# Later high parts for the fourth query weights, and turned keys one group earlier, in an eight-core paged attention kernel

## What was changed

Cached keys of group 3 now come turned through DRAM as well. The round trip (store, then load back, of 1.25 MiB in place of 1 MiB) moves on SyncE's queue from behind the fourth group's weights (`load_w(4)`) to ahead of them; its four gathers are now issued one in step 0 and three in step 1, the last of these behind the normalising of group 1's fourth head. Values of group 1 move from the second gathered cache part to the first: a chunk of the first is 4 columns of 128 (3 before), of the second 7 (9 before). `load_w(3)` stands ahead of `load_wo(1)`. In step 1 ScalarE makes all high parts of group 3's query weights at the step's end; in the later steps the first of the four stays ahead of the outputs.

```diff
-KT_FROM = 4
-KV_PARTS = (((0, 2), (0, 1)), ((2, KT_FROM), (1, GROUPS)))
+KT_FROM = 3
+KV_PARTS = (((0, 2), (0, 2)), ((2, KT_FROM), (2, GROUPS)))
...
             load_w(1)
             load_w(2)
             load_wo(0)
-            load_wo(1)
-
-            for g in range(3, GROUPS + 3):
-                if g - 3 >= 2:
-                    load_wo(g - 3)
+            load_w(3)
+
+            for g in range(4, GROUPS + 3):
+                load_wo(g - 3)
                 if g == KT_AHEAD:

                     sp.wait_ge(kt_gathered, 16 * CC)
...
                 inverse_rms_q(0, 1)
-                gather_kv(1, range(1, 2))
                 cached_v_low(0)
...
                 inverse_rms_k(1)
-                gather_kv(1, range(2, 3))
+                gather_kv(1, range(1, 2))
                 normalise(0, 1)
                 rope_sum_k(1)
                 normalise(0, 2)
+                gather_kv(1, range(2, 3))
+                inverse_rms_q(1, 0)
                 gather_kv(1, range(3, CC))
-                inverse_rms_q(1, 0)
-                gather_kt(0, 0)
                 normalise(0, 3)
                 rope_sum_q(1, 1)
                 inverse_rms_q(1, 1)
-                gather_kt(0, 1)
+                gather_kt(0, 0)
...
-                if w and m > 0:
+                if w and n > 1:
                     wq_high(m + 1, 0)
                 if prev:
                     outputs_high(p)
...
                 if w:
-                    for c in range(1, HC):
+                    for c in range(1 if n > 1 else 0, HC):
                         wq_high(m + 1, c)
...
-KT_GATHERS = {0: (1, 1), 1: (0, 1), 2: (0, 1)}
-KT_AHEAD = 5
+KT_GATHERS = {0: (1,), 1: (1, 1, 0, 1)}
+KT_AHEAD = 4
```

## The computation

```python
x = x + einsum('bij,bkj->bik', x, adapter_weight[adapter_id])   # y, (8, 128, 512)
q = einsum('bsd,ed->bse', x, Wq)        # 32 heads of 128; 8 groups of 4 heads
k = einsum('bsd,ed->bse', x, Wk)        # 8 key heads, one to a group
v = einsum('bsd,ed->bse', x, Wv)
q, k = rope(rmsnorm(q, q_norm_w), pos), rope(rmsnorm(k, k_norm_w), pos)
kc = k_cache[block_table]; vc = v_cache[block_table]            # 16 pages of 32 keys
scores = where(valid, q @ concat([kc, k]).T / sqrt(128), -1e30) # 640 keys
o = softmax(scores) @ concat([vc, v])
x = x + einsum('bse,de->bsd', o, Wo)    # all in float32
```

## Where the time went without the edit

| what | before |
|---|---|
| time, median of 3 | 171.84 us (171.79 to 172.9) |
| profiled execution | 172.25 us; span of its slowest core 170.4 us |
| spans of the 8 cores | 165.1 to 170.4 us |
| TensorE busy | 159.3 us, 93% of the span |
| GpSimd, VectorE, ScalarE busy | 130.8, 121.2, 108.6 us |
| TensorE's longest wait but for the start (L1295, outputs of group 0) | 3.6 us, on ScalarE's `oT_hi` |
| granted TensorE clock, 53.4 to 58.0 us | 0.63 of full speed |
| output projection of group 0, from 53.38 | 4.6 us |
| output projection of group 2, to 93.53 | 2.75 us |
| turning cached keys of one group (L1270), in the chain | 0.44 us |
| DMA rate, 74 to 76 us and 76 to 78 us | 8 and 296 GB/s |
| DMA moved | 29.02 MB |

### Its profile

How to read it: one execution, slowest core, us unless ns; L and a number is a source line. 1 busy time by engine, 2 the same in 40 slices (tenths; PEclk the granted TensorE clock), 3 DMA queues, 4 the chain that set the end, 5 groups by cost and what they waited for, 6 DMA issues and landing times.

```text
span 170.4 us, 2832 instructions; the slowest of 8 cores (165.1 to 170.4 us)
## 1 busy us (share of the span) xinstructions
PE 159.3 (93%) x924; PEld 138.6 (81%) x924; DVE 121.2 (71%) x291; ACT 108.6 (64%) x294; POOL 130.8 (77%) x152
## 2 busy tenths in 40 slices
PE   6999998969964999999999999999999999999991
PEld 2498797858853899989988999899989998987890
DVE  3733785964764588688778878798979997788731
ACT  3223564564726668697678966797778876796530
POOL 6873689894695867999599969999899989993060
PEclk9999899999998799998899889999999999999999
DMA  3989689999999461719999868052005200520001
GB/s 32 318 208 294 166 231 316 335 352 330 309 342 254 132 211 62 246 48 260 260 311 345 258 177 200 0 158 92 0 0 160 90 0 0 171 83 0 0 0 62
DMA packets 12868, 29.02 MB, mean 170 GB/s; under 512 B 884, under 2 KB 5750, under 8 KB 11830
## 3 DMA queue, kind: packets, MB, share of 16 engines
q1 hardware_dynamic: 10706, 22.55, 44.2%
q0 software_dynamic: 1616, 5.77, 11.1%
q10 hardware_dynamic: 532, 0.53, 1.0%
HBM read 27.53 MB, written 1.31 MB: 169 GB/s over the span
## 4 chain that ended last, share of the span: by engine, by line
PE 69%; DMA 26%; ACT 2%; SPq 1%; issue 0%; DVE 0%; DVEq 0%
DMA w_raw<-qkv_w_t 22%; PE ps_late L1173 6%; PE ps_early L1228 5%; PE ps_out L1295 5%; PE ps_out L1299 5%; PE ps_out L1296 5%; PE ps_early L1255 4%; PE ps_early L1248 4%; PE ps_early L1249 4%; PE ps_scores L1124 4%; PE ps_scores L1129 4%; PE ps_scores L1137 4%; PE ps_turn L1228 3%; DMA probs<-adapter_w_t,adapter_at 3%; PE ps_late L1181 3%; PE ps_late L1180 3%
## 5 line engine op out<-in xcount | busy, mean ns | idle before, releaser
L412 POOL TENSOR_SCALAR probs<-probs,row_inv 128x640 f32<-128x640 f32 x32 | 34.0, 1063 | 7.9 <-DVE row_inv L849 7.6
L841 DVE CUSTOM_DVE_ANT_0 probs<-ps_scores,mask,rstd 128x640 f32<-128x640 f32 x28 | 24.7, 881 | 11.8 <-PE ps_scores L1137 11.5
L579 ACT ACTIVATE probs<-probs,lowest 128x640 f32<-128x640 f32 x32 | 26.7, 834 | 9.7 <-DVE lowest L841 9.7
L406 POOL TENSOR_TENSOR wo_lo<-wo_raw,wo_hi 128x512 fp32r<-128x512 f32 x16 | 20.6, 1294 | 13.3 <-ACT wo_hi L574 13.3
L1173 PE MATMUL ps_late<-w_raw,yT 128*128 128x256 f32 x96 | 23.1, 386 | 2.3 <-DMA w_raw<-qkv_w_t 2.2
L1173 PEld LDWEIGHTS ps_late<-w_raw,yT 128*128 128x128 f32 x96 | 17.7, 191 | 4.9 <-DMA w_raw<-qkv_w_t 2.7
L574 ACT ACTIVATE wo_hi<-wo_raw 128x512 fp32r<-128x512 f32 x32 | 19.0, 634 | 4.0 <-PE ps_out L1299 4.0
L853 DVE TENSOR_TENSOR pT_lo<-ps_early,pT_hi 128x512 fp32r<-128x512 f32 x22 | 15.2, 690 | 4.2 <-ACT pT_hi L587 4.2
L1295 PE MATMUL ps_out<-wo_lo,oT_hi 128*128 128x512 f32 x32 | 13.7, 427 | 3.6 <-ACT oT_hi L655 3.6
L827 DVE TENSOR_TENSOR wo_lo<-wo_raw,wo_hi 128x512 fp32r<-128x512 f32 x16 | 14.4, 915 | 1.2 <-ACT wo_hi L574 1.2
L437 POOL TENSOR_TENSOR rstd<-mean_sq,minus_half 128x1 f32<-128x1 f32 (+2 forms) x18 | 13.5, 752 | 1.5
(11 more groups left out here) (177 smaller groups left out, 443.5 us busy)
## 6 DMA issues: line engine op xcount, KB each, us to landing
wo_raw<-out_w_t SPq DMA_DIRECT2D x8, 1024.0 KB, 6.2
w_raw<-qkv_w_t SPq DMA_DIRECT2D x7, 1024.0 KB, 12.6
w_raw<-qkv_w_t SPq DMA_DIRECT2D x8, 512.0 KB, 10.0
kt_turned<-kt_raw SPq DMA_DIRECT2D x1, 1024.0 KB, 5.0
w_raw<-qkv_w_t ACTq DMA_DIRECT2D x1, 512.0 KB, 5.9
w_raw<-qkv_w_t POOLq DMA_DIRECT2D x1, 512.0 KB, 7.2
probs<-x_t SPq DMA_DIRECT2D x1, 256.0 KB, 3.7
out<-out_sb SPq DMA_DIRECT2D x2, 128.0 KB, 2.0
```

The costliest lines, as they stand in the source:

```text
L406: pool.tensor_tensor(wo_lo[:, h, :], wo_raw[:, g % 2, h, :], wo_hi[:, h, :].bitcast(F32), ALU.subtract).then_inc(wo_lo_pool, 1)
L412: pool.tensor_scalar(row, row, row_inv[:, n % 2, h:h + 1], 1.0, ALU.mult, ALU.mult).then_inc(normed, 1)
L579: act.activation(row, row, ACT.Exp, bias=lowest[:, n % 2, h:h + 1], scale=-1.0, accum_out=row_sum[:, n % 2, h:h + 1]).then_inc(exp_done, 1)
L841: dve.tensor_tensor_reduce(probs[:, s, h, :].rearrange("p (j k) -> p j k", j=2), score_banks(n, h)[:, :, 0:KHALF], mask[:, :].rearrange("p ...
```

## Timing with the edit

Run time went up by 5.8%.

The changed kernel took 182.63 us (median of 4, 181.16 to 184.96), against 172.12 us before (median of 4, 171.79 to 172.9). The ratio is 1.0575, with a 95% interval of 1.046 to 1.0691.

The account below looks back on a forecast made before the run. TensorE, busy nearly throughout, was taken to bound the kernel through its stands for loads. Group 4's late weights cost +4.7, the clock +1.8, less perhaps 0.5, giving 177.9 us, range 174.5 to 181.

Parts of the forecast that it names:

- The main cause: Step 2: group 4's weights queue behind the keys' round trip, so the outputs' high part starts 4.7 us late.
- The gain of the other parts: Step 1 should end some 5.5 us earlier: 1.7 + 3.6 + 1.8, less about 1.6.
- the two vanished waits: TensorE's stands of 1.69 us for group 2's weights and 3.6 us ahead of group 0's output projection go.
- GpSimd's low parts of the output weights: Step 1: done at 52.57, they become the limit, taking about 1.6 us off the gain.
- The failed step: Group 4's weights land near 75.5 us, behind the keys' round trip on the load queue.
- The first term: Last gather of the keys at about 52.6 us, two normalisings of 0.80 us behind 52.57, less 1.7 gained.
- The second term: Load back issued near 61.8, data from about 2.8 us later; 1.31 and 1.57 MB at 265 GB/s take 10.9 us.
- The clock: After the stand in step 2 a lowered clock costs about 1.8 us, less perhaps 0.5 after the rest.

## Afterwards

### Why the prediction was wrong in size and right in direction

**The main cause, right.** It was forecast that putting the keys' trip through DRAM ahead of group 4's weights on the one load queue would make these weights late for step 2, by more than the change wins in step 1. That is the main cause of the measured slowdown. In the changed kernel ScalarE waited 7.4 to 14.5 us for them before group 1's outputs, and each core's span is the moment of their landing plus 98.0 to 99.3 us. With that order alone put into the kernel before (and the last gather of the keys one step earlier, as it needs), it took 184.3 us, 12 to 13 more. With the turned keys begun at group 4 again, the trip behind these weights, and all the rest of the change kept, it took 167.1 and 169.4 us, less than before. The order is forced by a need: group 3's keys must be back by the end of step 2. With group 4's weights put ahead of the trip and group 3's keys still turned through DRAM, the ratio to the kernel before was 1.0276 in place of 1.0575, and the wait was for the keys.

**The gain of the other parts, right where it was read, smaller in the time.** The forecast took 5.5 us for the two vanished waits in step 1. On core 7, whose trace it was made from, the projection that ends the step was over at 51.98 us in place of 57.99, 6.0 earlier. As forecast, GpSimd's low parts of the output weights became the limit there, with waits of 0.97 and 0.45 us. In the time of the slowest core, the kernel with neither late weights nor late keys gained 2 to 4 us.

**The failed step: the landing of group 4's weights near 75.5 us.** The predicted 177.9 us rested on it, and it was worked out from one core. It is the sum of a last gather at 52.6 us, 9.2 to the issue of the load back, and 13.7 from there to the landing (2.8 to a start, then 2.88 MB at 265 GB/s, 10.9 us). For core 7 it came out well: the gather came at 52.97, the load back was issued at 61.95 (61.8 forecast), the weights landed at 76.27. Its span grew by 5.2 us, where 6.0 was summed. But the time is that of the slowest of eight cores, where the landing was at 83.85 us, 8.35 later than forecast. Two terms of the sum failed there, with a range that let them vary too little.

**The first term: the moment of the last gather.** It was put at 52.6 us, as the front of the kernel was taken to be only quicker. On the eight cores it came at 52.97 to 59.42, and on the slowest core it came 6.8 us late, most of the 8.35. There TensorE had waited 3.90 us in step 0 for group 1's weights, and on two others 1.95 and 0.88 (gathers at 57.06 and 55.89 us). This wait comes with the new front. In the two profiles with the old one (the kernel before, and the same with only the new order) it was at most 0.48 us on any core. In each of the six profiles with the new one its longest was 1.46 to 3.90 us. The same front lateness is left in the kernel with group 4's weights ahead and the loads behind the keys held back: its slowest core (171.9 us) waited 3.37 us for group 1's weights and only 1.19 for the keys. The larger first cache part is in all six, but it wasn't tried alone, so which part of the front makes the wait stays open.

**The second term: from the issue of the load back to the landing.** Forecast were 13.7 us; measured were 10.6 to 17.5 by core, with a mean of 14.4. That is near the mean, and up to 3.8 us short; on the slowest core 1.4 of the 8.35 are from here. That it came near on core 7 (14.3) was in part luck: 3.9 MB moved there, not 2.88, at 275 GB/s counted from the issue on.

**The clock, wrong but small.** A cost of 1.8 us was added for the lowered clock behind the wait, less 0.5. The clock did fall, to 0.50 of full speed (1.2 in place of 2.4 GHz) in 76.8 to 82.0 us on core 7. But from the outputs' high part to the end that core needed 98.8 us before and 98.8 after. The kernel before had a lowered clock too (0.85 over 76 to 86 us), and over the whole rest the mean was 0.97 in both (stretch, its us, busy PE, PEld, DVE, ACT, POOL, clock, DMA share, GB/s; before, then after):

```profile
71.56:170.40 98.84, 95.38 (x588) 85.48 (x586) 77.24 (x166) 71.17 (x184) 77.73 (x78) 0.97 0.39 117
76.80:175.60 98.80, 95.09 (x577) 84.89 (x577) 77.17 (x164) 70.88 (x185) 74.27 (x75) 0.97 0.30 103
```

**What the stretch consists of.** In the changed kernel 3.3 to 4.2 MB moved on a core in it, not 2.88, since loads issued behind moved data before the weights had landed. With those held back 2.88 MB moved, but it still took 11.6 to 16.1 us, on average 14.2 in place of 14.4, and the time was 181.5 us; so they do not explain the late weights. Holding back does help the late keys when the weights go first. With group 4's weights ahead of the trip the ratio was 1.0276, and with nothing issued behind the load back it was 1.0067; that load's time fell from 11.0 to 7.6 us on average, and from at most 13.7 to at most 9.0. The Trainium skill says, in "DMA: Bandwidth & Descriptors", under "Queues, rings and completion order", that completion is not first-in-first-out over one issuing engine's transfers. The bytes measured show later loads under way before an earlier one had landed; whether one of them also completed first was not read. Why one core needs 10.6 us and another 17.5 for the same two transfers stays open: mean rates of 235 to 318 GB/s were seen on the eight cores in overlapping stretches, and no run had the others idle. On that, the Trainium skill's "HBM Reference", under "Specifications (TRN2)", has two cores sharing one memory's bandwidth, which no run here tests.

### What to carry to other kernels

A load that moves up on a queue moves all behind it down: look up who waits first for each of these, and when. A sum made on one core holds for that core; where the metric is the slowest of eight, take the start of the chain and the transfer times from all cores, and put the worst into the range. Data that make a round trip through DRAM need the trip's own time, and what is issued behind them can matter: holding back loads that nobody needs yet brought the keys in 3.4 us earlier on average, but the weights behind the trip only 0.2.

### What the runs showed of the hardware

- A load of 1.31 MB in rows of 640 bytes landed 6.4 to 9.0 us (mean 7.6) after its issue with nothing issued behind it on its queue, and 6.6 to 13.7 us (mean 11.0) with 2.6 MB or more of later loads issued behind it, on all eight cores in either case. Whether the later loads of the same core or those of the others make the difference isn't shown.
- The same two transfers, 2.88 MB, took 11.6 us on one core and 16.1 on another in one execution, with no later loads of the same queue in between (181 to 207 GB/s on the three cores read, with the DMA engines 68 to 73% busy).
- A wait of TensorE of 10.3 us was followed by 5.2 us at half clock, yet the rest took 98.8 us as before on that core: the kernel before had lowered clocks of its own there, and the mean over the rest was 0.97 in both.
